# A decoder block over 16 pairs of sequences: the router's work placed between two minima, a reordered prologue, and half of the rotation's additions on VectorE

## The chip, the cores and the metric

One core of a Trainium2 chip. The metric is the device time of one execution in microseconds; lower is better. A core has TensorE (PE, matrix products), VectorE (DVE), ScalarE (ACT), GpSimd (POOL) and SyncE (SP, which here only issues transfers). Each runs its own list of instructions in order, and they meet at semaphores.

## The reference

Inputs are x (32 sequences of 112 tokens, 256 wide) and a context (32 x 375 x 256). Cut to its core:

```python
x = x + self_attention(layernorm(x))        # q, k, v from 16 small 16x16 maps; rotary angles over the
                                            # whole width on q and k; one causal softmax of width 256
x = x + cross_attention(ctx, layernorm(x))  # one head: softmax(qp kp^T / 16) vp, then Wo and bias
h = layernorm(x)
logits = h @ router_w.T + router_b          # 8 experts
e = argmax(logits); p = softmax(logits)[e]
x = x + p * (h @ expert_w[e].T + expert_b[e])
```

All of it is in 32-bit floats.

## The kernel before

**Tiling.** A step handles one pair of sequences (G = 2, NP = 16 pairs), 112 tokens on the partitions. The work of a pair is spread over several steps, so that in step s the engines work on five pairs at once: the first norm of pair s + 3, the self-attention's projections and rotation of s + 2, its softmax and output of s + 1, the cross-attention of s, the router of s - 1, and the row numbers and scatter of s - 2. `steps` runs steps 0 and 1 by themselves, steps 2 to 11 in a loop of two steps per turn, and steps 12 to 17 by themselves. After them come the experts.

**Order.** There is no planner: each engine's order of work is what its own `step` function and its prologue write down, and the engines wait for one another by semaphores that count pairs.

**Names in a step.** On TensorE: `cross_queries` (L412), `ranks` (L455 to L459), `first_scores` (L378), `cross_scores` (L424, into banks 6 and 7), `first_probs_T` (L385), `first_transposes` (L347), `cross_probs_T` (L431), `first_y` (L392), `first_product` (L356), `cross_z` (L441), `first_v` (L368), `cross_transposes` (L401), `cross_out` (L449, into banks 6 and 7 too). `cross_scores` waits until VectorE's `cross_residual` (tile rowx, L877) has read the output of the pair before from those banks (semaphore d_x2).

On VectorE: `cross_residual` (rowx), `router_norm` (statistics st of rowx, L796), `deviation` (std, L823), `first_min` (sm, L840), `route_rows` and `route_row` (rk to pos, L919 to L931), `cross_min` (mnx, L865, once for each sequence), `first_sum` (ri), `norm_means` (mv, L804), `first_residual` (tile x1, shown as x, L854), `cross_sum` (rix), `cross_norm`, `rotate` (tq and tk, L829 and L831: projections times cosine and sine), `router_bias` (lg, L888), `router_max` (mxr, L896), `route` (dif L902, key L906, idx L909, oh L912), `first_norm`.

On GpSimd: `powers` (ve to nm, L1136 to L1141: the inverse deviation of norm 0, 1 or 2), `scatter` (rows to DRAM sorted by expert, L1171), `with_bias` (x1b, L1157), `rotated` (the sums qr and kr that complete the rotation, L1149). On ScalarE: `norm` (h, L638), `first_probs` (p, L694), `cross_probs` (xp, L725), `evacuate` (PSUM to SBUF, L645), `values` (v), `routing` (er, the exponentials of the router's softmax, L718).

**After the steps.** Rows are grouped by expert into 35 tiles of 128, in five turns of seven. Two turns' tables are made early, in step 15 (`early_turns`); the others after step 17 (`other_turns`). For a tile: SyncE loads the rows (er_rows), ScalarE normalises them (eh, L673), TensorE turns them (L518) and multiplies (L527), VectorE adds bias and the residual (ey L1012, eo L1015), GpSimd stores them by row number (L1186). Tiles 0 to 6 stand inside the steps 16 and 17.

**Prologue.** Before step 0, the first two pairs are brought up to where the steps take over, and the weights of the cross-attention are multiplied together (`fold_weights`, L469, and `fold_biases`), as is the router's matrix with the value and output weights (`router_values`, `router_out`).

## Time and profile before

| what | value |
|---|---|
| time, median of 3 runs | 342.91 us (342.32 to 343.01) |
| the profiled execution | 340.42 us, span 338.6 us |
| TensorE busy | 301.7 us, 89% of the span |
| VectorE busy | 241.8 us, 71% |
| GpSimd busy | 199.3 us, 59% |
| ScalarE busy | 182.6 us, 54% |
| mean granted TensorE clock | 0.977 |
| bytes moved | 47.92 MB, mean 142 GB/s |
| chain that ended last, by engine | TensorE 56%, VectorE 22%, issue 10%, DMA 4%, ScalarE 3% |

The span is the time from the first to the last instruction of the profiled execution. A busy share is the time in which an engine had an instruction running. The chain that ended last is followed back from the last instruction, at each step to what released it. In a timeline, a row is one instruction or several alike in succession ("x8"): start, duration, engine, line, what it writes and reads, and in brackets how long the engine sat idle before it and who released it. Rows overlap a little where an engine is pipelined.

### The profile page before, as it was taken

To read this page: it belongs to the slowest core of one execution; us is meant where nothing else is said; L and a number is where in the kernel's file an instruction comes from. 1 tells how busy PE (TensorE), PEld (TensorE's weight loads), DVE (VectorE), ACT (ScalarE), POOL (GpSimd) and SP (SyncE) were. 2 spreads that over 40 slices of the span, in tenths; PEclk is the share of its full clock that TensorE was granted. 3 is DMA by queue.
4 is the path that set the end of the run, shared out by engine and by line. 5 is a ranking of instruction groups with operands and counts; after the bars stand their busy time and mean duration, and the time that the engine had idled before them with its cause. 6 is when DMAs were issued, how large, how long until landed. Compare 5 with 4: busy or idle time off the path is not lost.

```text
span 338.6 us, 7376 instructions
## 1 busy us (share of the span) xinstructions
PE 301.7 (89%) x1850; PEld 255.0 (75%) x1851; DVE 241.8 (71%) x802; ACT 182.6 (54%) x577; POOL 199.3 (59%) x383
## 2 busy tenths in 40 slices
PE   8898999999899989998998999999988876698960
PEld 8786989788787969796978888797967654476750
DVE  1453569797878788796978797987874656777770
ACT  2527565556656655655555556666554355366630
POOL 2641536575665848484757566584833644677772
PEclk9999999999999999999999999999999979799995
DMA  7663686151525333352615151533330054367620
GB/s 273 258 197 130 247 339 211 39 203 57 184 55 184 80 158 115 136 172 77 207 41 204 55 184 55 184 91 152 117 125 3 28 142 136 115 200 204 202 89 16
DMA packets 16279, 47.92 MB, mean 142 GB/s; under 512 B 2712, under 2 KB 11017, under 8 KB 13954
## 3 DMA queue, kind: packets, MB, share of 16 engines
q1 hardware_dynamic: 12322, 37.39, 32.8%
q0 software_dynamic: 3504, 8.96, 7.9%
q10 hardware_dynamic: 432, 1.33, 1.0%
q8 instruction: 8, 0.13, 0.2%
q14 instruction: 13, 0.11, 0.1%
HBM read 38.72 MB, written 9.38 MB: 142 GB/s over the span
## 4 chain that ended last, share of the span: by engine, by line
PE 56%; DVE 22%; issue 10%; DMA 4%; ACT 3%; POOL 2%; DVEq 1%; SPq 1%; POOLq 1%; ACTq 0%
PE bank L424 12%; PE bank L527 7%; PE bank L441 6%; PE bank L449 5%; PE bank L412 5%; DVE lg L888 4%; PE bank L356 4%; DVE st L796 3%; PE bank L392 3%; PE bank L378 3%; PE bank L368 2%; PE bank L347 2%; DMA xs<-in_x 2%; DVE x L854 2%; PE bank L431 2%
## 5 line engine op out<-in xcount | busy, mean ns | idle before, releaser
L1171 POOL DMA_INDIRECT routed_rows<-rowx,pos x32 | 32.0, 999 | 48.9 <-DVE pos L931 40.5
L424 PE MATMUL bank<-cx,qt 128*112 128x375 f32 x128 | 44.0, 486 | 6.6 <-DVE rowx L877 4.5
L441 PE MATMUL bank<-xpT,cx 128*128 128x112 f32 x384 | 45.4, 275 | 0.8 <-DVE x L854 0.8
L441 PEld LDWEIGHTS bank<-xpT,cx 128*128 128x128 f32 x384 | 45.2, 192 | 1.1 <-DVE x L854 1.0
L1136 POOL TENSOR_SCALAR ve<-mv 112x2 f32<-112x2 f32 x48 | 11.1, 231 | 57.3 <-DVE mv L804 56.2
L527 PE MATMUL bank<-wexp,ehT 128*128 x140 | 39.1, 406 | 4.0 <-ACT ehT L682 4.0
L1186 POOL DMA_INDIRECT out<-eo,eid x35 | 34.7, 990 | 13.2 <-issue 7.8
L424 PEld LDWEIGHTS bank<-cx,qt 128*112 128x112 f32 x128 | 21.3, 176 | 22.0 <-issue 8.6
L888 DVE SCALAR_TENSOR_TENSOR lg<-rowx,wrt 112x8 f32<-112x8 f32 x32 | 32.8, 1065 | 0.0
L449 PE MATMUL bank<-wvo,zT 128*112 128x264 f32 x128 | 31.2, 387 | 0.4 <-ACT zT L645 0.4
L638 ACT ACTIVATE h<-xs,nm,rs 112x256 f32<-112x256 f32 x32 | 17.5, 592 | 25.5 <-POOL nm L1141 25.5
L527 PEld LDWEIGHTS bank<-wexp,ehT 128*128 128x128 f32 x140 | 25.6, 203 | 7.4 <-issue 5.0
L854 DVE SCALAR_TENSOR_TENSOR x<-bank,ri,xs 112x264 f32<-112x264 f32 x32 | 14.3, 488 | 22.5 <-issue 19.9
L356 PE MATMUL bank<-h1T,wself 128*128 128x224 f32 x128 | 29.4, 355 | 0.4 <-ACT h1T L645 0.4
L412 PE MATMUL bank<-h2T,wqk 128*128 128x224 f32 x128 | 26.9, 353 | 0.9 <-ACT h2T L645 0.9
L412 PEld LDWEIGHTS bank<-h2T,wqk 128*128 128x128 f32 x128 | 24.2, 190 | 2.3 <-issue 1.1
L645 ACT ACTIVATE zT<-bank 128x224 f32<-128x224 f32 x32 | 11.1, 346 | 27.0 <-PE bank L441 27.0
L673 ACT ACTIVATE eh<-er_rows 128x256 f32<-128x256 f32 x35 | 20.8, 596 | 8.6 <-DMA er_rows<-routed_rows 8.3
L449 PEld LDWEIGHTS bank<-wvo,zT 128*112 128x112 f32 x128 | 21.3, 177 | 5.0 <-ACT zT L645 0.6
L1139 POOL TENSOR_TENSOR rs<-ve,mhalf 112x2 f32<-112x2 f32 x32 | 22.7, 708 | 2.7
L356 PEld LDWEIGHTS bank<-h1T,wself 128*128 128x128 f32 x128 | 23.0, 190 | 1.5 <-issue 0.4
L733 ACT ACTIVATE qt<-bank,bqk 128x224 f32<-128x224 f32 x32 | 14.3, 448 | 17.0 <-PE bank L412 17.0
(146 smaller groups left out, 718.6 us busy)
## 6 DMA issues: line engine op xcount, KB each, us to landing
cx<-in_ctxs SPq DMA_DIRECT2D x16, 1518.0 KB, 6.3
er_rows<-routed_rows SPq DMA_DIRECT2D x35, 130.0 KB, 2.5
xs<-in_x SPq DMA_DIRECT2D x16, 224.0 KB, 2.7
wexp<-in_w_expert SPq DMA_DIRECT2D x1, 2048.0 KB, 9.1
routed_rows<-padt POOLq DMA_DIRECT2D x2, 520.0 KB, 5.9
bexp<-in_b_expert SPq DMA_DIRECT2D x1, 1024.0 KB, 11.0
wfold<-in_w_fold ACTq DMA_DIRECT2D x1, 768.0 KB, 6.1
out<-eo,eid POOLq DMA_INDIRECT x35, 2.7
```

The costliest lines, as they stand in the source:

```text
L356: m = pe.matmul(ps[:, c], wself[:, n, c], h1T[:, c].rearrange("p g t -> p (g t)"), start=True, stop=True)
L412: m = pe.matmul(ps_qt[c].rearrange("p g t -> p (g t)"), wqk[:, n, c * P:(c + 1) * P], h2T[:, n].rearrange("p g t -> p (g t)"), start=(n == ...
L424: m = pe.matmul(ps_xs[g], qt[:, c, g], cx[:, slot, g, NAT + c * S:NAT + (c + 1) * S], start=(c == 1), stop=(c == 0))
L441: m = pe.matmul(ps_z[c][:, g], cx[:, slot, g, n * D + c * P:n * D + (c + 1) * P], xpT[:, g, n], start=(n == 0), stop=(n == ST - 1))
L449: m = pe.matmul(ps_o[g], zT[:, c, g], wvo[:, c], start=(c == 0), stop=(c == HALF - 1))
L527: m = pe.matmul(ps_tile[k][:, D:2 * D], ehT[:, k, c], wexp[:, bass.ds(starts[k] + c * D, D)], start=(c == 0), stop=(c == HALF - 1))
L673: act.activation(eh[:, k], er_rows[:, k, 0:D], ACT.Identity, bias=er_rows[:, k, C_SHIFT:C_SHIFT + 1], scale=er_rows[:, k, C_RSTD:C_RSTD + ...
L854: a = dve.scalar_tensor_tensor(out=x1[:, slot, g], in0=ps_y[g], scalar=ri1[:, g:g + 1], in1=xs[:, slot, g], op0=ALU.mult, op1=ALU.add)
L888: a = dve.scalar_tensor_tensor(out=lg[:, g], in0=rowx[:, slot, g, 0:E], scalar=row[:, slot, g, C_RSTD:C_RSTD + 1], in1=wrt[0:T, (2 * HALF ...
L1139: pool.tensor_tensor(rs[n, slot][:, :], ve[n][:, :], mhalf[0:T, :], ALU.pow).then_inc(g_pow[n], 1)
L1171: pool.indirect_dma_start(out=scratch, out_offset=bass.IndirectOffsetOnAxis(ap=pos[:, slot, g:g + 1].bitcast(U32), axis=0), in_=row[:, slo ...
L1186: pool.indirect_dma_start(out=out_rows, out_offset=bass.IndirectOffsetOnAxis(ap=eid[:, k:k + 1], axis=0), in_=eo[:, k], in_offset=None, bo ...
```

## The change

Four things are moved or given to another engine; no value that is computed changes.

1. In a step, VectorE's `router_bias`, `router_max` and the first part of `route` (dif) stand between the two calls of `cross_min`, and the rest of `route`, now `route_key` (key, idx, oh), behind the second. They stood behind the rotation. For this the third norm's `norm_means` stands directly behind `router_norm`, its `powers` on GpSimd ahead of the scatter, and ScalarE's `routing` behind the second `cross_probs`.
2. kr, the keys' half of the rotation's sums, is computed on VectorE directly behind `rotate` (`rotated_keys`); qr stays on GpSimd.
3. In the prologue the second load of x stands ahead of the rest of the constants, w_fold is loaded by SyncE in place of ScalarE, and the norm and transposes of pair 1 stand ahead of the router's values; `router_out` stands behind `first_probs_T`.
4. In step 16 the router's work of pair 15 stands ahead of the expert tiles on VectorE, and behind tile 1 on ScalarE.

```diff
--- before.py
+++ after.py
@@ -249,7 +249,7 @@
         d_st = [sem(f"d_st{n}") for n in range(3)]
         d_mv = [sem(f"d_mv{n}") for n in range(3)]
 
-        g_const, g_q, g_k, g_x1b, g_id = (sem(n) for n in "g_const g_q g_k g_x1b g_id".split())
+        g_const, g_q, d_kr, g_x1b, g_id = (sem(n) for n in "g_const g_q d_kr g_x1b g_id".split())
 
         d_gate, g_gate, pe_warm = sem("d_gate"), sem("g_gate"), sem("pe_warm")
         g_ve = [sem(f"g_ve{n}") for n in range(3)]
@@ -278,6 +278,11 @@
             return nc.values_load_multi_w_load_instructions(
                 tab[0:1, bass.ds(turn * TW, RING)], engines=(engine,), min_val=0, max_val=most,
                 skip_runtime_bounds_check_because="experts are clamped to E - 1, and a tile ends with its region at most")[1]
+
+        def rotated_part(eng, t, dst, done):
+            for c in range(HALF):
+                a = eng.tensor_tensor(dst[:, c].rearrange("p g t -> p (g t)"), t[:, 0, c], t[:, 1, 1 - c], ALU.add)
+            a.then_inc(done, 1)
 
         block = stack.enter_context(nc.Block())
 
@@ -306,8 +311,9 @@
             load_x(0, 0)
             sp.dma_start(cst[:, 0:K_COS], consts[:, 0:K_COS]).then_inc(l_ident, 16)
             sp.dma_start(wrt[:, :], w_router).then_inc(l_router, 16)
+            load_x(1, 1)
             sp.dma_start(cst[:, K_COS:], consts[:, K_COS:]).then_inc(l_cst, 16)
-            load_x(1, 1)
+            sp.dma_start(wfold[:, :, :, :].rearrange("p a c m -> p (a c m)"), w_fold).then_inc(l_fold, 16)
             sp.dma_start(wout[:, :, :].rearrange("p c m -> p (c m)"), w_out).then_inc(l_out, 16)
             sp.dma_start(bfold[:, :], b_fold).then_inc(l_bfold, 16)
             sp.dma_start(bout[:, :], b_out.to_broadcast([T, DX])).then_inc(l_bout, 16)
@@ -371,7 +377,7 @@
 
             def first_scores(p):
                 wait(pe, g_q, p + 1)
-                wait(pe, g_k, p + 1)
+                wait(pe, d_kr, p + 1)
                 wait(pe, d_min1, p * G)
                 for g in range(G):
                     for c in range(HALF):
@@ -599,16 +605,16 @@
             pe.wait_ge(a_self, 1)
             first_product(0, 0)
             first_product(0, 1)
+            first_transposes(1)
             pe.wait_ge(a_vr, 1)
             first_v(0)
-            first_transposes(1)
             pe.wait_ge(l_fold, 16)
             fold_weights(0)
             first_scores(0)
             first_product(1, 0)
             first_product(1, 1)
+            first_probs_T(0)
             router_out()
-            first_probs_T(0)
             first_y(0)
             pe.wait_ge(a_fold, 1)
             pe.wait_ge(a_wor, 1)
@@ -627,7 +633,6 @@
         def _(act):
             act.dma_start(wself[:, :, :, :].rearrange("p a c m -> p (a c m)"), w_self).then_inc(l_self, 16)
             act.dma_start(wval[:, :, :].rearrange("p c m -> p (c m)"), w_value).then_inc(l_value, 16)
-            act.dma_start(wfold[:, :, :, :].rearrange("p a c m -> p (a c m)"), w_fold).then_inc(l_fold, 16)
             act.wait_ge(l_self, 16)
             act.activation(wself[:, 0], wself[:, 0], ACT.Copy, scale=-SCALE).then_inc(a_self, 1)
 
@@ -738,6 +743,8 @@
                         tile_norm(0, n)
                     for n in range(4):
                         tile(0, n)
+                        if n == 1:
+                            routing(s - 1)
                 if isinstance(s, int) and s == NP + 1:
                     tile(0, 6)
                 if live(s + 1):
@@ -750,6 +757,9 @@
                     evacuate(h1T[:, :, :, :], ps_T, pe_h1T, s + 3, pe_v, s + 2, a_h1T)
                 if live(s):
                     cross_probs(s, 1)
+                if live(s - 1) and not (isinstance(s, int) and s == NP):
+                    routing(s - 1)
+                if live(s):
                     for g in range(G):
                         evacuate(xpT[:, g], ps_xpT[g], pe_xpT, s * G + g + 1, pe_z, s * HALF, a_xpT)
                     evacuate(zT[:, 0], ps_z[0], pe_z, s * HALF + 1, pe_o, s, a_z)
@@ -761,16 +771,14 @@
                     values(s + 2, k)
                 if live(s + 1):
                     evacuate(h2T[:, :, :, :], ps_T, pe_h2T, s + 2, pe_qt, (s + 1) * HALF, a_h2T)
-                if live(s - 1):
-                    routing(s - 1)
                 if isinstance(s, int) and s == NP:
                     tile(0, 4)
                     tile(0, 5)
 
             norm(0, 0, 0, h1, lambda g: xs[:, 0, g, E:], a_h1, pe_h1T)
             evacuate(h1T[:, :, :, :], ps_T, pe_h1T, 1, pe_v, 0, a_h1T)
+            norm(1, 0, 1, h1, lambda g: xs[:, 1, g, E:], a_h1, pe_h1T)
             router_values()
-            norm(1, 0, 1, h1, lambda g: xs[:, 1, g, E:], a_h1, pe_h1T)
             values(0, 0)
             evacuate(h1T[:, :, :, :], ps_T, pe_h1T, 2, pe_v, 1, a_h1T)
             fold_queries()
@@ -823,13 +831,18 @@
                 dve.reciprocal(std[:, slot], rs[0, slot][:, :]).then_inc(d_std, 1)
 
             def rotate(p, n):
-                ps, t, ready, used, done = ((ps_q, tq, pe_q, g_q, d_tq), (ps_k, tk, pe_k, g_k, d_tk))[n]
+                ps, t, ready, used, done = ((ps_q, tq, pe_q, g_q, d_tq), (ps_k, tk, pe_k, d_kr, d_tk))[n]
                 wait(dve, ready, p + 1)
                 wait(dve, used, p)
                 dve.tensor_tensor(t[:, 0].rearrange("p c (g t) -> p (c g) t", g=G), ps.rearrange("p c (g t) -> p (c g) t", g=G),
                                   cos, ALU.mult)
                 dve.tensor_tensor(t[:, 1].rearrange("p c (g t) -> p c g t", g=G), ps.rearrange("p c (g t) -> p c g t", g=G),
                                   sin, ALU.mult).then_inc(done, 1)
+
+            def rotated_keys(p):
+                wait(dve, d_tk, p + 1)
+                wait(dve, pe_s, p)
+                rotated_part(dve, tk, kr, d_kr)
 
             def first_min(p):
                 for g in range(G):
@@ -901,8 +914,9 @@
                 wait(dve, a_er, p * G)
                 dve.tensor_tensor(dif[:, :, :], lg[:, :, :], mxr[:, :, :].to_broadcast([T, G, E]), ALU.subtract
                                   ).then_inc(d_dif, 1)
+
+            def route_key(p):
                 dve.wait_ge(d_dif, p + 1)
-
                 dve.scalar_tensor_tensor(out=key[:, :, :], in0=dif[:, :, :], scalar=0.0, in1=falling,
                                          op0=ALU.is_ge, op1=ALU.mult).then_inc(d_key, 1)
                 dve.wait_ge(d_key, p + 1)
@@ -1036,12 +1050,11 @@
 
                     cross_residual(s - 1, 1 - k, 16 + (half - 1 + k) * 16 * G)
                     router_norm(s - 1, 1 - k)
+                    norm_means(s - 1, 2)
                 if live(s + 2):
                     deviation(s + 2, k)
                 if live(s + 1):
                     first_min(s + 1)
-                if isinstance(s, int) and s == NP:
-                    norm_means(s - 1, 2)
                 if live(s - 2):
                     route_rows(s - 2, k)
                     route_row(s - 2, k)
@@ -1049,10 +1062,14 @@
                     cross_min(s, 0)
                 if live(s + 1):
                     first_sum(s + 1)
+                if live(s - 1):
+                    router_bias(s - 1, 1 - k)
+                    router_max(s - 1)
+                    route(s - 1)
                 if live(s):
                     cross_min(s, 1)
-                if live(s - 1) and not (isinstance(s, int) and s == NP):
-                    norm_means(s - 1, 2)
+                if live(s - 1):
+                    route_key(s - 1)
                 if live(s + 1):
                     first_residual(s + 1, 1 - k)
                 if live(s):
@@ -1065,16 +1082,13 @@
                 if live(s + 2):
                     rotate(s + 2, 0)
                     rotate(s + 2, 1)
+                    rotated_keys(s + 2)
                 if isinstance(s, int) and s == NP:
                     dve.wait_ge(d_tab, EARLY_TURNS)
                     dve.wait_ge(l_bexp, 16)
                     starts.extend(table(tab_b, 0, mybir.EngineType.DVE, (E - 1) * D))
                     for n in range(4):
                         tile(0, n, 16, starts)
-                if live(s - 1):
-                    router_bias(s - 1, 1 - k)
-                    router_max(s - 1)
-                    route(s - 1)
                 if live(s + 3):
                     first_norm(s + 3, 1 - k, (half + k) * 16 + 32)
                     norm_means(s + 3, 0)
@@ -1083,18 +1097,20 @@
 
             first_norm(0, 0, 16)
             norm_means(0, 0)
-            centred_router()
             dve.wait_ge(d_mv[0], 1)
             first_norm(1, 1, 16)
             norm_means(1, 0)
+            centred_router()
             own_constants()
             deviation(0, 0)
+            deviation(1, 1)
             rotate(0, 0)
             rotate(0, 1)
-            deviation(1, 1)
+            rotated_keys(0)
             first_min(0)
             rotate(1, 0)
             rotate(1, 1)
+            rotated_keys(1)
             first_sum(0)
             first_residual(0, 0)
             cross_norm(0, 0)
@@ -1142,13 +1158,9 @@
                                    ).then_inc(g_rs[n], 1)
 
             def rotated(p):
-                for t, dst, ready, done in ((tq, qr, d_tq, g_q), (tk, kr, d_tk, g_k)):
-                    wait(pool, ready, p + 1)
-                    wait(pool, pe_s, p)
-                    for c in range(HALF):
-                        a = pool.tensor_tensor(dst[:, c].rearrange("p g t -> p (g t)"), t[:, 0, c], t[:, 1, 1 - c],
-                                               ALU.add)
-                    a.then_inc(done, 1)
+                wait(pool, d_tq, p + 1)
+                wait(pool, pe_s, p)
+                rotated_part(pool, tq, qr, g_q)
 
             def with_bias(p, slot):
                 wait(pool, d_x1, p + 1)
@@ -1191,13 +1203,11 @@
             def step(s, k, half):
                 if live(s + 2):
                     powers(s + 2, 0, k)
-                if isinstance(s, int) and s == NP:
+                if live(s - 1):
                     powers(s - 1, 2, 1 - k)
                 if live(s - 2):
 
                     scatter(s - 2, k, 16 + (half - 1) * 16 * G)
-                if live(s - 1) and not (isinstance(s, int) and s == NP):
-                    powers(s - 1, 2, 1 - k)
                 if live(s + 1):
                     powers(s + 1, 1, 1 - k)
                 if live(s):
@@ -1213,7 +1223,8 @@
             powers(0, 0, 0)
             pool.wait_ge(g_rs[0], 1)
             powers(1, 0, 1)
-            rotated(0)
+            pool.wait_ge(d_tq, 1)
+            rotated_part(pool, tq, qr, g_q)
             padding_rows(0)
             padding_rows(1)
             rotated(1)
```

## Rows read from the trace of the kernel before

**Rows 1.** Chain of waits by time: start us, us, what; steps 2, 12, 14.

```profile
59.85 2.77 PE bank L424 x8
...
217.18 2.75 PE bank L424 x8
...
247.94 2.52 PE bank L424 x8
```

**Rows 2.** TensorE's timeline, steps 7 to 9: start, us, instruction, idle before, releaser.

```profile
138.56 2.77 PE L424 MATMUL bank<-cx,qt 128*112 128x375 f32 x8 [0.30 <-issue]
...
144.13 0.45 PE L431 MATMUL bank<-cst,xp 112*128 112x112 f32 x3
...
152.76 1.02 PE L378 MATMUL bank<-kr,qr 128*112 128x112 f32 x8
154.73 2.77 PE L424 MATMUL bank<-cx,qt 128*112 128x375 f32 x8 [0.96 <-DVE rowx L877]
...
168.76 1.02 PE L378 MATMUL bank<-kr,qr 128*112 128x112 f32 x8
170.09 2.77 PE L424 MATMUL bank<-cx,qt 128*112 128x375 f32 x8 [0.32 <-issue]
```

**Rows 3.** TensorE's timeline, step 1 to 2.

```profile
44.45 2.69 PE L424 MATMUL bank<-cx,qt 128*112 128x375 f32 x8
...
58.22 1.02 PE L378 MATMUL bank<-kr,qr 128*112 128x112 f32 x8
```

**Rows 4.** VectorE's timeline, step 7 to 8.

```profile
140.79 0.54 DVE L865 TENSOR_REDUCE mnx<-bank 112x1 f32<-112x375 f32 x1
...
141.36 0.55 DVE L865 TENSOR_REDUCE mnx<-bank 112x1 f32<-112x375 f32 x1
...
143.63 0.89 DVE L854 SCALAR_TENSOR_TENSOR x<-bank,ri,xs 112x264 f32<-112x264 f32 x2 [1.56 <-issue]
...
145.50 0.25 DVE L804 BATCH_NORM_AGGREGATE mv<-st 112x2 f32<-112x6 f32 x2 [0.18 <-DVE st L796]
...
147.76 2.44 DVE L888 SCALAR_TENSOR_TENSOR lg<-rowx,wrt 112x8 f32<-112x8 f32 x2
...
151.68 0.18 DVE L912 TENSOR_TENSOR oh<-cst,idx 112x16 bf16<-112x16 f32 x1
...
153.50 0.89 DVE L877 SCALAR_TENSOR_TENSOR rowx<-bank,rix,x1b 112x264 f32<-112x264 f32 x2 [0.51 <-issue]
...
155.44 0.27 DVE L840 CUSTOM_DVE_ANT_0 sm<-bank,cst 112x112 f32<-112x112 f32 x1 [0.20 <-issue]
```

**Rows 5.** VectorE's timeline, a window inside the row lg.

```profile
148.18 2.02 DVE L888 SCALAR_TENSOR_TENSOR lg<-rowx,wrt 112x8 f32<-112x8 f32 x1
```

**Rows 6.** GpSimd's timeline, step 7.

```profile
144.20 0.23 POOL L1136 TENSOR_SCALAR ve<-mv 112x2 f32<-112x2 f32 x1
...
145.59 0.19 POOL L1141 TENSOR_TENSOR rowx<-rowx,nmean 112x2 f32<-112x2 f32 x1
...
147.49 1.45 POOL L1157 TENSOR_TENSOR x1b<-x,bvo 112x264 f32<-112x264 f32 x2
...
150.13 1.28 POOL L1149 TENSOR_TENSOR kr<-tk 128x224 f32<-128x224 f32 x2
```

**Rows 7.** VectorE's timeline, the routing of the last pair in the tail.

```profile
281.65 0.36 DVE L888 SCALAR_TENSOR_TENSOR lg<-rowx,wrt 112x8 f32<-112x8 f32 x2
```

**Rows 8.** GpSimd's timeline, beside rows 7.

```profile
281.81 0.97 POOL L1186 DMA_INDIRECT out<-eo,eid  x1 [0.30 <-DVE eo L1015]
```

**Rows 9.** The chain of waits in order of time, in the prologue.

```profile
2.62 6.78 DMA xs<-in_x
```

**Rows 10.** TensorE's timeline, in the prologue.

```profile
13.62 0.73 PE L347 MATMUL bank<-cst,h 112*128 112x112 f32 x4 [0.51 <-ACT h L638]
```

**Rows 11.** VectorE's timeline, step 15.

```profile
264.27 0.55 DVE L865 TENSOR_REDUCE mnx<-bank 112x1 f32<-112x375 f32 x1 [0.71 <-ACT xp L725]
```

**Rows 12.** TensorE's timeline, in the tail.

```profile
283.83 1.13 PE L527 MATMUL bank<-wexp,ehT 128*128 x4 [2.96 <-ACT ehT L682]
```

## The prediction

> **What bounds the kernel now.** I read the page's busy shares first: TensorE 89%, VectorE 71%, GpSimd 59%. TensorE is nearly full, but a share over the whole span hides which wait ends last in a step, so next came the chain of waits. It shows one scores product of the cross attention (L424) per step, and gives the pace: step 2 begins at 59.85, step 12 at 217.18, step 14 at 247.94 [rows 1]. Ten steps of the loop take 157.33 us, 31.47 a pair. Then TensorE's timeline: between L378 and L424 it idles, and the row at 154.73 names its releaser, VectorE's rowx (L877) [rows 2]. L424 writes the bank that rowx reads. L378 started at 152.76 and holds TensorE some 0.9, so L424 could have started at 153.65 and lost 1.1 there; the other step of the pair (L378 at 168.76, L424 at 170.09) lost some 0.4. Without both, the pair 138.56 to 170.09 would be 31.53 - 1.5 = 30.0.
>
> A second bound from the same engine: in step 1, where the products run back to back, L424 to L378 is 58.22 - 44.45 = 13.77 [rows 3], against 152.76 - 138.56 = 14.20 in the loop [rows 2]. So TensorE alone could do a step in some 14.65 at best.
>
> VectorE's timeline says why rowx is late. It runs without a pause from x (L854, 143.63) to the end of rowx (153.50 + 0.89 = 154.39): 10.76 us [rows 4]. The routing of the last pair takes 147.76 to 151.86 of that (lg to oh), 4.0 us without the overlap with its neighbours, for seven tiny instructions. The two lg instructions are 2.44; one alone is 2.02 [rows 5], and it ends just as GpSimd's run of x1b and qr ends (x1b from 147.49, kr from 150.13) [rows 6]. The same pair of lg in the tail is 0.36, beside a GpSimd DMA_INDIRECT [rows 7, 8]. So here lg is held by GpSimd's additions, not by its own work.
>
> **Part 1: the routing leaves this stretch.** That takes 4.0 us off the way from x to rowx. What is late next is the new work at the same place: kr, two additions of 224 columns. Nothing shows them on VectorE. From below: a product of 448 columns takes 0.53 from one to the next (mv at 145.50 to lg at 147.76 holds four such) [rows 4], so 0.6 for both with nothing in the way. From above: they stand where lg stood and also read two SBUF tiles, so they may be held as long, until GpSimd's run ends, now one addition pair (kr) shorter: 2.44 + 0.6 = 3.0. I take 2.5, nearer to the upper end, because lg is the row at the very place. The way from x to rowx's end becomes 10.76 - 4.0 + 2.5 = 9.3 (8.8 where the loop's back edge, some 0.5 before rowx at 153.50, doesn't fall); bounds 7.4 and 9.8.
>
> The Trainium skill (SBUF — State Buffer, Who interferes with whom) says that a VectorE instruction with two SBUF inputs and a GpSimd instruction that reads SBUF shut each other out for a whole instruction. It speaks against putting kr on VectorE; taken strictly it would let kr in after one GpSimd instruction each, 0.7 + 0.7 + 0.6 = 2.0, and the sum would change by under 0.3. The row of 2.02 is longer than one instruction of the run, so the trace agrees on the lock but not on its length.
>
> Is 9.3 short enough? TensorE, from x's start, is ready for L424 at 153.65 - 143.63 = 10.0. So rowx ends 0.7 to 1.2 before it, and L424 no longer waits.
>
> **Part 2: what comes behind rowx.** TensorE's L385, directly behind L424 (2.6), needs the softmax of the next pair. Now sm starts 1.05 after rowx's end (154.39 to 155.44) [rows 4], and L385, 1.9 after sm, finds its input just ready. The norm_means of the routing's norm (0.25 and the 0.18 wait for the statistics) come ahead of sm: + 0.4, so L385 can start 3.4 after rowx's end. That is covered if rowx ends 0.8 before L424's start; 0.7 in the edge step leaves 0.1 open, and the upper bound 9.8 would leave 0.6 there. As a ring for the edge step: L385 to x 2.4, x to rowx 9.3, rowx to L385 3.4, together 15.1 against TensorE's 15.0. So VectorE and TensorE come out level, and the pair stays at 30.0 to 30.1.
>
> **Part 3: the routing between the minima.** VectorE's first minimum is at 140.79, the second at 141.36, and x waits until 143.63 [rows 4]: 1.56 idle behind the one mv. The two lg at 0.36 together [rows 7] and five more at 0.2 each are 1.35. They need the powers of GpSimd, 144.20 to 145.78, so 1.58 [rows 6], which stand directly behind the other powers; mv is 1.2 after rowx, and the powers end some 3.1 after it, where the first minimum has ended too (3.2). So lg runs at 2.5 after L424's start, the second minimum at 3.4 instead of 2.8. What waits for it: ScalarE's second xp, and TensorE's L431 at 144.13, 5.57 after L424 [rows 2]; xp is done at 4.8, cover 0.8. ScalarE's two er (0.5) come behind that xp and ahead of xpT, which L441 wants at 6.5: done at 5.7. Queued behind the waiting lg on VectorE: second minimum, key, idx, oh, x. oh ends 4.6 after L424, x starts at 5.0. This is tight but free. GpSimd's scatter starts 0.7 later, and its powers for x are wanted only at 7.2. Cost 0; without the cover, 0.6 a step.
>
> So a pair takes 30.0 (bounds 29.3 and 30.8). Ten steps: 150.0 instead of 157.33: **-7.3**. Steps 12 and 13 (217.18 to 247.94, 30.76) become 30.1: **-0.6**. Step 1, 44.45 to 59.85, 15.40, becomes 14.9: **-0.5**.
>
> **Part 4: prologue.** TensorE idles 0.51 before the transposes of pair 1 at 13.62, on ScalarE's h [rows 10]. Behind that h stands GpSimd, and behind it the second xs, which took 6.78 from issue to landing [rows 9]. Ahead of it or beside it in the queues stood wfold's 768 KB and the constants' 292 KB, half of the 2.1 MB that had moved by then. Now xs goes first and lands 1.5 to 2.5 earlier; the idle 0.51 goes. wfold moves from ScalarE's queue, third, to SP's, behind the constants; the bytes ahead of it are the same, so it lands near 9.4, long before the folded weights want it at some 13.5. The later loads (wout, the biases, the first context) are each one issue (0.5) later on SP, and are wanted late. router_out behind first_probs_T covers ScalarE's copy of p1T: 0.3. kr on VectorE stands where TensorE still folds weights, so it costs nothing; without that cover, up to 0.6. centred_router behind the norm of pair 1 would hold router_values, and so L356, by some 0.5 if xs didn't come earlier. I take **-0.8**, bounds -1.3 and +0.5.
>
> **Part 5: drain and tail.** In step 15 the routing of pair 14 stands ahead of the second minimum at 264.27 [rows 11], and there its GpSimd powers are the late ones: rowx ends there some 3.4 before that minimum, the powers' results come 3.1 after rowx, and lg, mxr and dif take 0.75. **+0.5**, because the tables behind it start the loads of rows. Then the gain: TensorE idles 2.96 before the product of tile 4 at 283.83, its input held by ScalarE [rows 12]. In ScalarE's order the er of pair 15 stand ahead of that tile, and VectorE computes their dif behind four tiles of its own. Now dif comes ahead of those tiles, which wait for TensorE anyway. The idle time goes, and with it ranks, the last tables, the loads and GpSimd's stores that end the kernel all come earlier by 2.96. Net **-2.5**, bounds -3.2 and 0.
>
> **The sum.** -7.3 - 0.6 - 0.5 - 0.8 - 2.5 = -11.7. The profiled execution took 340.42 (span 338.6, so 1.8 lies around it, left as it is) and becomes 328.7. It lies 2.5 below the median of 342.91, and the median becomes **331.2**.
>
> **Rivals.**
> A. VectorE's ring stays the bound: kr is held 3.0, GpSimd's qr is held by kr, and p1 comes late behind the added mv; a step is 15.35. For it: the row of 2.02 and the small margin of part 2. Against: 4 us of routing are gone from the stretch. Ten steps are 153.5, so -3.8; steps 1, 12 and 13 -0.4 together; the ends as above: -7.5, 335.4.
> B. Prologue and tail give nothing, the loop as forecast: -8.4, 334.5. For it: both ends hang on transfers and on other engines' queues; against: the idle 2.96 has a named releaser.
> C. Slower. Place: lg between the minima meets GpSimd's scatter. If the two lg take their old 2.44 there and dif 0.2 more, the second minimum comes 2.3 later, L431 waits 1.5 in each of some 12 steps, and a step is 16.5 against 15.73: + 9.2 - 0.8 - 2.5 = + 5.9, 348.8. It decides once the second minimum is more than 1.8 later than I put it. Against: lg at 281.65 is 0.36 while a DMA_INDIRECT runs from 281.81 [rows 7, 8].
> D. The moved work doesn't do what it says: the powers aren't ready between the minima, lg stalls there by what it saved later, and the pace stays at 15.7. With the gains of the ends 339.6, without them no change. Against: the powers' 1.58 fits ahead of the first minimum's end.
>
> The Trainium skill (same page and section) infers that descriptor generation uses only the write side of the shared ports, so it would not hold lg; the trace agrees (0.36).
>
> **How the numbers follow.** The forecast has 0.54 (own range 328.0 to 333.5), A 0.20, B 0.13, C 0.07, D 0.06, half of it without the ends. The range has to reach A and B and their spread: 328.0 to 337.0 leaves out C, D and a little below. A change of under 0.2% (0.7 us) can't be told from none here. Faster: forecast, A, B and half of D, 0.90; same: the other half of D, 0.03; slower: C, 0.07.
>
> **What would show it.** L424's idle time before it gone, and no name of rowx there; step starts 15.0 apart; kr on VectorE at 0.6 to 3.0 for two; lg at 0.35 for two; L431 without idle; L527 of tile 4 without the 2.96. I would be wrong if L385 or L431 shows a new wait of a microsecond, if lg stays long beside DMA_INDIRECT, or if x starts later than 5.1 after L424.

## The result

324.39 us (median of 4 runs, 324.31 to 324.66) against 342.62 for the kernel before, run again beside it (341.67 to 343.01): ratio 0.9473, interval 0.9452 to 0.9495. The forecast had the direction and not the size: 331.2 (328.0 to 337.0), so the change brought 18.2 us where 11.7 were forecast, and the time lies under the range.

The profiled execution took 324.34 us, span 322.3, granted clock 0.976 (before 0.977). Its busy table: engine, busy us, share of the span, instructions.

```profile
span 322.3 us, 7380 instructions
PE 295.3 (92%) x1850; PEld 254.0 (79%) x1851; DVE 228.3 (71%) x834; ACT 182.7 (57%) x577; POOL 183.3 (57%) x351
```

The chain of waits after, around the start of step 2, and its rows at steps 12 and 14 (start, us, what). L430 is the L424 of before, L384 the L378. They answer [rows 1].

```profile
57.41 0.88 PE bank L384 x8
58.29 2.52 PE bank L430 x8
60.81 0.20 PE bank L391 x2
...
204.57 1.58 PE bank L430 x5
...
233.82 2.21 PE bank L430 x7
```

In the first stretch all of it is TensorE now, product after product. TensorE's timeline after, step 8, which answers [rows 2]:

```profile
145.03 1.02 PE L384 MATMUL bank<-kr,qr 128*112 128x112 f32 x8
145.88 2.69 PE L430 MATMUL bank<-cx,qt 128*112 128x375 f32 x8
148.41 0.35 PE L391 MATMUL bank<-cst,p 112*112 112x112 f32 x2
148.60 0.64 PE L353 MATMUL bank<-cst,h 112*128 112x112 f32 x4
149.08 0.45 PE L437 MATMUL bank<-cst,xp 112*128 112x112 f32 x3
149.37 1.08 PE L398 MATMUL bank<-v,p1T 112*112 112x264 f32 x4
150.29 0.92 PE L362 MATMUL bank<-h1T,wself 128*128 128x224 f32 x4
```

No idle stands in it, and the next step's cross scores start at 160.53: 14.65 later. All ten steps of the loop take 14.61 to 14.65. VectorE's timeline of the same stretch, which answers [rows 4]:

```profile
148.18 0.34 DVE L901 SCALAR_TENSOR_TENSOR lg<-rowx,wrt 112x8 f32<-112x8 f32 x2
...
149.36 0.16 DVE L920 SCALAR_TENSOR_TENSOR key<-dif,cst 112x16 f32<-112x16 f32 x1
...
150.56 0.89 DVE L867 SCALAR_TENSOR_TENSOR x<-bank,ri,xs 112x264 f32<-112x264 f32 x2 [0.63 <-PE bank L398]
...
154.80 1.48 DVE L284 TENSOR_TENSOR kr<-tk 128x224 f32<-128x224 f32 x2
...
158.28 0.89 DVE L890 SCALAR_TENSOR_TENSOR rowx<-bank,rix,x1b 112x264 f32<-112x264 f32 x2 [0.89 <-issue]
...
160.98 0.27 DVE L853 CUSTOM_DVE_ANT_0 sm<-bank,cst 112x112 f32<-112x112 f32 x1 [0.54 <-PE bank L384]
```

It now waits ahead of x, rowx and sm (0.63, 0.89, 0.54). Before, it never waited for TensorE between x and rowx, only for its own statistics (0.18, twice) and, in every second step, at the loop's back edge (0.51 ahead of rowx). The two lg are 0.34, the two kr 1.48.

Where the time went, from the starts of the cross scores and of the tail's products. All numbers are us; forecast and measured are changes of the two profiled executions.

| stretch | before | after | forecast | measured |
|---|---|---|---|---|
| start to step 1 | 44.45 | 43.45 | -0.8 | -1.00 |
| step 1 | 15.40 | 14.67 | -0.5 | -0.73 |
| ten steps of the loop | 157.33 | 146.29 | -7.3 | -11.04 |
| steps 12 to 14 | 44.30 | 42.95 | -0.6 | -1.35 |
| step 15 to the tail's first tile transpose | 11.61 | 12.86 | +0.5 | +1.25 |
| from there to the last store's issue | 58.58 | 55.14 | -3.0 | -3.44 |
| after it | 6.93 | 6.94 | 0 | 0 |
| sum | | | -11.7 | -16.3 |

The remaining 2 us of the 18.2 are in the baseline: the profiled execution of before lay 2.2 under the median of 342.62, that of after on its own. The two rows of the tail compare one execution with one. The stretch from the first tile transpose to the last store's issue, 55.14 here, took 56.32 and 58.57 in two other executions of the changed kernel, so its -3.44 is uncertain by about as much; the steps of the loop are the same to 0.05 in all of them.

### The profile page after: what moved, and what is told of

Its sections match the earlier page's. It is cut to its first block, busy times and chain, and to the rows that moved or that the text cites. A ratio compares the mean times of both kernels' runs of the same rounds, so it can differ in the third digit from the quotient of the medians.

```text
span 322.3 us, 7380 instructions
## 1 busy us (share of the span) xinstructions
PE 295.3 (92%) x1850; PEld 254.0 (79%) x1851; DVE 228.3 (71%) x834; ACT 182.7 (57%) x577; POOL 183.3 (57%) x351
## 4 chain that ended last, share of the span: by engine, by line
PE 82%; DVE 6%; issue 3%; ACT 2%; DMA 2%; POOL 1%; POOLq 1%; SPq 1%; DVEq 0%; ACTq 0%
PE bank L430 12%; PE bank L447 12%; PE bank L455 8%; PE bank L533 8%; PE bank L362 7%; PE bank L418 7%; PE bank L374 5%; PE bank L398 5%; PE bank L384 4%; PE bank L437 3%; PE bank L353 2%; PE bank L598 2%; PE bank L524 2%; PE bank L407 2%; DMA er_rows<-routed_rows 2%
## 5 line engine op out<-in xcount | busy, mean ns | idle before, releaser
L430 PE MATMUL bank<-cx,qt 128*112 128x375 f32 x128 | 43.0, 479 | 0.0
L430 PEld LDWEIGHTS bank<-cx,qt 128*112 128x112 f32 x128 | 21.3, 177 | 13.4 <-ACT qt L738 0.2
L890 DVE SCALAR_TENSOR_TENSOR rowx<-bank,rix,x1b 112x264 f32<-112x264 f32 x32 | 14.3, 488 | 19.9 <-PE bank L455 15.5
L284 POOL TENSOR_TENSOR qr<-tq 128x224 f32<-128x224 f32 x32 | 22.5, 723 | 5.3 <-DVE tq L839 5.3
L1169 POOL TENSOR_TENSOR x1b<-x,bvo 112x264 f32<-112x264 f32 x32 | 25.3, 807 | 0.0
```

The source lines that it names most:

```text
L284: a = eng.tensor_tensor(dst[:, c].rearrange("p g t -> p (g t)"), t[:, 0, c], t[:, 1, 1 - c], ALU.add)
L430: m = pe.matmul(ps_xs[g], qt[:, c, g], cx[:, slot, g, NAT + c * S:NAT + (c + 1) * S], start=(c == 1), stop=(c == 0))
L1169: a = pool.tensor_tensor(x1b[:, slot, g], x1[:, slot, g], bvo[:, :], ALU.add)
```

## The experiments

Each kernel ran beside the kernel before, and a ratio is to those runs. The pieces of code are cut down to what differs, with remarks put in; where a part stands alone, "+" adds it to the kernel before and "-" takes the others out of the changed kernel. Kernels of one group ran on the same chip. The chips' runs of before had medians 342.66 (first group), 343.16 (second) and 341.88 (third).

### First group: one part of the change at a time

**Part 1 alone** (router's work between the minima; kr on GpSimd, prologue and step 16 as before).

```diff
-                    rotated_keys(s + 2)            # and GpSimd's rotated() does kr again
...
-            first_transposes(1)                    # prologue, and step 16's order, as before
```

> The kernel before with one part of the change: in each step the routing stands between the two minima, with its norm_means, powers and exponentials; kr stays on GpSimd, prologue and step 16 as before. Theory 1 (VectorE's ring x, rowx, sm, p1 bounds the kernel before at two places of a step, ahead of the cross scores and, hidden in TensorE's busy time, behind them at the weight load of the transposes of p; 4 us less in the stretch free both): a step falls to 14.64 like in the changed kernel, so 11.0 for the ten steps of the loop, 1.4 for steps 12 and 13, 0.7 for step 1, less up to 1.3 in step 15: 342.6 - 11.9 = 330.7 (329.5 to 332). Theory 2 (only the wait for the bank counts, and the further 0.35 a step comes from kr leaving GpSimd, which then answers earlier): a step is 15.0, 342.6 - 8.0 = 334.6.

Measured: 329.69 (328.85 to 331.11), ratio 0.9627, interval 0.9558 to 0.9696. The loop takes 146.27, the whole gain of the changed kernel's loop. VectorE's timeline of this kernel, the row that ended its ring:

```profile
160.39 0.89 DVE L911 SCALAR_TENSOR_TENSOR rowx<-bank,rix,x1b 112x264 f32<-112x264 f32 x2 [2.41 <-PE bank L463]
```

Against the changed kernel's 0.89, VectorE has 2.4 us to spare ahead of rowx. The ring is open by this part alone, and the steps are 14.61 to 14.65 as in the changed kernel.

**Part 2 alone** (kr on VectorE, all else as before).

```diff
+                    rotated_keys(s + 2)            # behind rotate(); GpSimd does qr alone
```

> The kernel before with one part of the change: kr is added on VectorE directly behind the rotation; the routing stays behind it. Theory 1 (the ring): kr takes up the time in which lg was held, lg then runs against a shorter run of GpSimd; the stretch from x to rowx is 10.76 - 4.0 + 1.5 for kr and 1.3 to 2.6 for the routing, 9.6 to 10.9, so 0 to 1.0 less a step: 332 to 343, most likely 338. Theory 2 (kr leaving GpSimd is worth 0.35 a step by itself): at least 4.5 less, below 338, and the hidden part of the step gone while rowx is still the releaser ahead of the cross scores.

Measured: 338.79 (338.03 to 339.36), ratio 0.9882, interval 0.9816 to 0.9948. The loop takes 154.12: -3.2. Its VectorE and TensorE:

```profile
147.69 1.47 DVE L288 TENSOR_TENSOR kr<-tk 128x224 f32<-128x224 f32 x2
149.09 1.24 DVE L922 SCALAR_TENSOR_TENSOR lg<-rowx,wrt 112x8 f32<-112x8 f32 x2
```

```profile
152.57 1.02 PE L392 MATMUL bank<-kr,qr 128*112 128x112 f32 x8
154.22 2.77 PE L438 MATMUL bank<-cx,qt 128*112 128x375 f32 x8 [0.63 <-DVE rowx L911]
```

kr stands where lg stood and takes 1.47. lg, behind it, falls from 2.44 to 1.24 [rows 4]: it starts 1.5 later behind x, and only qr is left of GpSimd's run, which ends at 150.30. rowx is still late, by 0.63 where it was 0.96 [rows 2]. The gain of the loop is all ahead of the cross scores. Over its ten steps the time from the first scores (L378 of before) to the cross scores (L424), beyond the 0.85 that it takes without a wait, falls from 7.5 to 4.2. What the steps lose behind the cross scores, 3.5 before, stays at 3.6.

**The prologue alone.**

```diff
+            load_x(1, 1)                           # ahead of the rest of the constants
             sp.dma_start(cst[:, K_COS:], consts[:, K_COS:]).then_inc(l_cst, 16)
...
+            first_transposes(1)                    # ahead of first_v(0)
```

> The kernel before with the prologue's part alone (order of loads, transposes and norm of pair 1 ahead of the router's values, router_out behind the transposes of p). By the traces the first cross scores start 1.0 earlier in the changed kernel (30.14 to 29.14). If that is the prologue's own: 342.6 - 1.0 = 341.6 (341.2 to 342.0). If part of it is kr on VectorE: 342.6 - 0.5.

Measured: 341.28 (10 runs, 337.99 to 342.19), ratio 0.9944, interval 0.9908 to 0.9981. Step 0 starts at 30.59, in the three siblings of this group with the old prologue at 31.05, 31.32 and 31.64. The loop stays at 157.36. On other chips the kernel before has it at 30.14 and the changed kernel at 28.78, 29.14 and 29.56, so the gain is of the size of what one kernel varies by.

**Step 16's order alone.**

```diff
+                        if n == 1:
+                            routing(s - 1)         # ScalarE, behind tile 1; VectorE: ahead of the tiles
```

> The kernel before with the part in step 16 alone: VectorE routes pair 15 ahead of the expert tiles, ScalarE's exponentials stand behind tile 1. By the traces, from the first tile's transposes to the product of tile 4 the changed kernel takes 7.93 instead of 10.74, and 0.6 less behind that. If this is the own worth of the part: 342.6 - 2.8 to 3.4, so 339.5. If the gain is lost behind it, where GpSimd's stores stand 1.28 apart: no change, 342.6.

Measured: 339.92 (10 runs, 338.92 to 340.82), ratio 0.9919, interval 0.9887 to 0.995. Its TensorE at the tiles, which answers [rows 12]:

```profile
281.69 1.03 PE L541 MATMUL bank<-wexp,ehT 128*128 x4
```

The 2.96 ahead of tile 4 are gone. From the first tile transpose to that product it takes 8.00, against 10.74 before.

Alone, the four bring 13.0, 3.9, 1.4 and 2.7: 21.0 together, against 16.9 to 18.2 for all at once in the three comparisons of the changed kernel. The surplus is near the 3.2 that part 2 has in the loop only as long as part 1 is not there.

### Second group: kr's price, a wait put back, and step 15

**The changed kernel again**, as the yardstick.

> The changed kernel as it is, to stand beside the others of this chip: 324.4 (324.0 to 324.8).

Measured: 325.38 (325.33 to 328.18), ratio 0.9492, interval 0.9417 to 0.9567, which is 1.0 above what was expected. In its profiled run of 328.18 the steps are the same 14.61 to 14.65; the tail from tile 4 on is 3 us longer. What differs between these two executions of one kernel is the tail with its stores, not the steps.

**kr back on GpSimd, the rest of the change kept.**

```diff
-                    rotated_keys(s + 2)
+                    rotated_part(pool, tk, kr, d_kr)   # on GpSimd, in rotated()
```

> The changed kernel with kr back on GpSimd, all else as changed. Theory 1 (the ring): VectorE's stretch loses kr's 1.5 and has more slack, GpSimd's next powers start some 1.0 later and have slack too: TensorE alone bounds, a step stays 14.64: 324.4 (324 to 325), and kr on VectorE was worth nothing. Theory 2 (kr leaving GpSimd is worth 0.35 a step): 324.4 + 0.35 x 13 = 329.

Measured: 326.87 (325.3 to 328.18), ratio 0.9528, interval 0.9444 to 0.9612, and steps of 14.61 to 14.65, loop 146.26. In the loop kr's move is worth 0.0. The median lies 1.5 above that of the changed kernel beside it, but the runs of both reach from 325.3 to 328.18; that kr is worth something outside the loop isn't shown.

**A wait put back ahead of rowx**: one reduction of 1536 columns (1.72 us).

```diff
+                if live(s - 1):
+                    dve.tensor_reduce(idle[:, 0:6], cst[0:T, K_COS:K_COS + D].rearrange("t (a d) -> t a d", a=1
+                                      ).to_broadcast([T, 6, D]), AX.X, ALU.add)
```

> The changed kernel with one reduction of 1536 columns on VectorE ahead of rowx in each step, into a tile that nobody reads: some 1.75 us of delay, of which 0.9 fall into VectorE's present wait for the output products. Rowx then ends about 0.1 before the cross scores could be late, so TensorE does not wait ahead of them. Theory 1 (the ring has a second place behind the cross scores): sm starts 0.5 to 0.7 later than now, the transposes of p have a slack of some 0.5, so 0 to 0.3 a step, 324.4 + 2 (324.4 to 328), and it shows at the weight load of the transposes of p. Theory 2 (only the wait ahead of the cross scores counts): 324.4.

Measured: 331.58 (331.43 to 332.3), ratio 0.9666, interval 0.959 to 0.9742; loop 151.53, steps of 15.54 and 14.75 in turn. Its TensorE, step 6:

```profile
119.52 2.76 PE L439 MATMUL bank<-cx,qt 128*112 128x375 f32 x8
122.64 0.40 PE L400 MATMUL bank<-cst,p 112*112 112x112 f32 x2 [0.37 <-ACT p L716]
122.89 0.67 PE L362 MATMUL bank<-cst,h 112*128 112x112 f32 x4
123.52 0.51 PE L446 MATMUL bank<-cst,xp 112*128 112x112 f32 x3
```

This was more than I expected (328 at most), at the place that theory 1 named. The cross scores (L439) don't wait at all. rowx delays sm behind it, sm ScalarE's exponentials p, and TensorE's transposes of p (L400, the L385 of before) come late. That the cross scores' wait for rowx is the only price of a late rowx falls with it.

**x1b of pair 15 moved ahead of step 15 on GpSimd.**

```diff
+                if isinstance(s, int) and s == NP - 1:
+                    with_bias(s, k)                # at the head of the step
...
-                    with_bias(s, k)                # behind the scatter
```

> The changed kernel with GpSimd's x1b of pair 15 moved to the head of step 15 (it stood behind the powers and the scatter). In the changed kernel's trace three tiny table instructions of VectorE (cum, w, w) take 0.63, 0.66, 0.62 instead of 0.16 while GpSimd does that x1b. Theory 1 (an instruction of VectorE with two SBUF inputs is held while GpSimd's addition runs): they take 0.16 each, the tables and the first tile come 1.3 earlier: 324.4 - 1.3 = 323.1. Theory 2 (they are slow by themselves, or what follows waits for the scatter instead): 324.4.

Measured: 325.34 (324.14 to 326.5), ratio 0.9493, interval 0.9411 to 0.9575; from step 15's cross scores to the first tile transpose 11.65 in place of 12.86. The trace shows the gain, the time beside its yardstick (325.38) doesn't. So it was run again with more runs, below.

### Third group: the hidden wait, and step 15 once more

**The changed kernel once more**, beside the next one.

> The changed kernel again, as the yardstick for the run beside it: 324.3 to 325.4 us, steps of 14.61 to 14.65 us.

Measured: 324.99 (324.43 to 327.93), ratio 0.9516, interval 0.9471 to 0.9561.

**x1b ahead of step 15, again.** The kernel of the second group; the "keys' bias" of the next text is this x1b.

> The changed kernel with one GpSimd operation moved (the second half of the keys' bias of pair 15 ahead of step 15), which in its profiled execution took 1.2 us out of step 15 (11.65 us from its cross scores to the first tile transpose, against 12.86). If step 15 is on the chain to the end, this kernel takes 1.2 us less than the changed kernel run beside it (323.1 to 324.2). Rival: the stores at the end are set by the output queue and not by the last product, and the gain is lost there: no difference (within 0.4 us).

Measured: 324.82 (324.35 to 327.71), ratio to before 0.9514 against 0.9516 for the changed kernel beside it. No difference beyond the scatter of the runs, though the trace has the gain again: 11.54 against 12.92. VectorE's tables in step 15, first of the changed kernel:

```profile
252.26 0.63 DVE L966 TENSOR_TENSOR_SCAN cum<-cst,til 1x8 f32<-1x8 f32 x1
252.92 0.67 DVE L1000 SCALAR_TENSOR_TENSOR w<-cum,cst 1x8 f32<-1x8 f32 x1
253.62 0.60 DVE L1002 SCALAR_TENSOR_TENSOR w<-til,w 1x8 f32<-1x8 f32 x1
...
257.79 0.89 DVE L890 SCALAR_TENSOR_TENSOR rowx<-bank,rix,x1b 112x264 f32<-112x264 f32 x2 [1.09 <-PE bank L455]
```

and then with x1b out of the way:

```profile
252.31 0.16 DVE L987 TENSOR_TENSOR_SCAN cum<-cst,til 1x8 f32<-1x8 f32 x1
252.51 0.15 DVE L1021 SCALAR_TENSOR_TENSOR w<-cum,cst 1x8 f32<-1x8 f32 x1
252.69 0.15 DVE L1023 SCALAR_TENSOR_TENSOR w<-til,w 1x8 f32<-1x8 f32 x1
...
257.84 0.89 DVE L911 SCALAR_TENSOR_TENSOR rowx<-bank,rix,x1b 112x264 f32<-112x264 f32 x2 [2.51 <-PE bank L463]
```

Three instructions of 0.15 take 0.6 to 0.67 each beside x1b: the 1.4 us of step 15. But rowx of pair 15 starts at the same time in both, since it waits for TensorE, and with it the router's work of that pair, the first tile's residual behind it, and GpSimd's first store (266.34 and 266.39). The tiles' products run 1.2 earlier, and TensorE then waits 1.15 for tile 5. So the rival's end came true, "no difference". The traces put it down to the router's work and not to the output queue as the rival said; no run moved that work to show it.

**A wait put behind rowx and ahead of sm**, where the cross scores can't feel it: a reduction of 768 or of 1280 columns (0.93 and 1.47 us).

```diff
+                if live(s + 1):
+                    dve.tensor_reduce(idle[:, 0:3], cst[0:T, K_COS:K_COS + D].rearrange("t (a d) -> t a d", a=1
+                                      ).to_broadcast([T, 3, D]), AX.X, ALU.add)       # 5 in the other kernel
```

> The changed kernel with one more VectorE reduction over 768 columns (0.96 us by the rate of the 1536-column one) in each step, behind rowx and ahead of sm, so that the cross scores' weights are not late and only what hangs on sm is: the exponentials and the values' weight loads behind them. VectorE waits 0.37 to 0.54 us ahead of sm now, which absorbs the first part; what is left, 0.4 to 0.6 us, reaches the weight load of L385. Theory 1 (a step is also lengthened by a late weight load, mostly without a visible idle of TensorE): a step grows by 0.1 to 0.35 us, the weight load's wait for ScalarE grows, and no idle stands ahead of the cross scores. Theory 2 (the step is set by the cross scores' weights alone): the steps stay at 14.63 us.

> The same with a reduction over 1280 columns (1.49 us by the rate of the 1536-column one): sm is late by 0.95 to 1.1 us. Theory 1: a step grows by 0.5 to 0.8 us, now with a visible idle of TensorE ahead of the values' product, and none ahead of the cross scores. Theory 2: the steps stay at 14.63 us, unless VectorE has become the bound of the step, which its rows would show by no idle left ahead of rowx.

Measured (one run each): 326.86, steps of 14.81 and 14.61 in turn; 334.43, steps of 15.35 and 14.99 in turn. The first sm came later by less than I expected: 0.21 and 0.39 with 768 columns, 0.75 and 0.92 with 1280. So one step of each pair stayed as it was with 768. TensorE with 768 columns, in the step that grew by 0.19 (PEld is a weight load; it is shown for the transposes of p alone):

```profile
148.58 0.26 PEld L400 LDWEIGHTS bank<-cst,p 112*112 112x112 f32 x2 [0.33 <-ACT p L716]
...
146.18 2.69 PE L439 MATMUL bank<-cx,qt 128*112 128x375 f32 x8
148.71 0.36 PE L400 MATMUL bank<-cst,p 112*112 112x112 f32 x2
148.90 0.64 PE L362 MATMUL bank<-cst,h 112*128 112x112 f32 x4
149.46 0.51 PE L446 MATMUL bank<-cst,xp 112*128 112x112 f32 x3
149.80 0.44 PE L407 MATMUL bank<-v,p1T 112*112 112x264 f32 x1
```

and the kernel before, the step behind the row 154.73 of [rows 2]:

```profile
157.21 0.27 PEld L385 LDWEIGHTS bank<-cst,p 112*112 112x112 f32 x2 [0.32 <-ACT p L694]
...
157.34 0.35 PE L385 MATMUL bank<-cst,p 112*112 112x112 f32 x2
157.53 0.64 PE L347 MATMUL bank<-cst,h 112*128 112x112 f32 x4
158.09 0.51 PE L431 MATMUL bank<-cst,xp 112*128 112x112 f32 x3
158.43 1.11 PE L392 MATMUL bank<-v,p1T 112*112 112x264 f32 x4
```

It is the same pattern. No product has an idle in brackets, but from the transposes of h to those of xp it is 0.56 in both (0.48 after the change), and then 0.34 (0.29). The hidden wait stands at the weight load, 0.32 and 0.33. The view of the waits between 60 and 200 us (who waited for whom: us, times, longest) has it too, here of the kernel before:

```profile
PEld bank L424 <- issue: 7.3, 9, 1.2
...
PE bank L424 <- DVE rowx L877: 4.5, 5, 1.0
PEld bank L385 <- ACT p L694: 3.9, 9, 0.6
...
PE bank L424 <- issue: 1.3, 4, 0.3
```

The two of PE are the visible waits, and the first is that of the same products' weight loads; none of the three is left after the change. The remaining one is the weight load of L385 waiting for the exponentials; after the change it is

```profile
PEld bank L391 <- issue: 1.7, 10, 0.2
PEld bank L391 <- ACT p L699: 0.6, 4, 0.2
```

and with 1280 columns put in

```profile
PEld bank L400 <- ACT p L716: 7.1, 10, 0.9
...
PE bank L400 <- ACT p L716: 1.3, 5, 0.3
```

The transposes of xp, which also hang on VectorE, wait for their input once in this stretch, 0.2, both before and with 1280 columns; they are not what the steps lose. Nor is it ScalarE's h, which stands ahead of p and comes late as well. In all these kernels p starts 0.03 to 0.04 (in every second step 0.17 to 0.18) after VectorE has written the minimum of the second sm, and so follows sm.

Against each other, by step of the loop: how late behind the start of the cross scores the second sm starts, and the weight load of the transposes of p; and by how much the step is longer than 14.63, without the visible idle ahead of the cross scores.

| kernel, step | second sm | weight load | step longer by |
|---|---|---|---|
| changed | 0.85 to 0.88 | 2.21 to 2.24 | 0 |
| 768 columns | 0.86; 1.05 | 2.21; 2.40 | 0; 0.19 |
| 1536 columns ahead of rowx | 1.16; 1.77 | 2.38; 3.12 | 0.12; 0.90 |
| before, steps 4 and 2 | 1.05; 1.41 | 2.40; 2.77 | 0.18; 0.54 |
| before, steps 8 and 7 | 1.12; 1.46 | 2.48; 2.68 | 0.25; 0.42 |
| 1280 columns | 1.40; 1.58 | 2.61; 2.94 | 0.36; 0.70 |

Taken by the start of the weight load, the steps of before fall into line with the ones in which only a wait was put in: 0.18 at 2.40, where 768 columns give 0.19; 0.42 and 0.54 at 2.68 and 2.77, between the 0.36 at 2.61 and the 0.70 at 2.94 of 1280 columns. One step of another kernel leaves the line, step 12 with 1536 columns (0.41 at 2.34, outside the loop); why is open. The rival, a step set by the cross scores' weights alone, falls: with 1280 columns those never wait, and VectorE still idles 0.9 ahead of rowx, but the loop takes 151.67.

## Why the prediction was wrong in size

**The bound.** That rowx, late through the routing behind the rotation, set the pace: right. Part 1 alone opened the ring.

**The loop, -7.3 forecast, -11.04 measured: the step that failed.** The prediction took the idle that stands ahead of L424, 1.5 of a pair, off 31.53, got 30.0, and put what a late VectorE costs behind L424 at nothing. The visible part was right. Measured from start to start (L378 to L424 1.97 and 1.33 in steps 7 and 8, against 0.85 without a wait) and added up over the ten steps it is 7.5. The other 3.5 is lost between L424 and L378, where a step takes 13.96 to 14.32 in place of 13.78, and no idle of a product shows it: the same late VectorE made sm late, and sm the weight load of L385. The numbers for it were at hand. From L424 to L378 it is 14.20 in the loop and 13.77 in step 1 [rows 2, 3], and 0.43 is what step 7 lost inside TensorE's busy stretch. The prediction read 14.65 out of that as what TensorE could do "at best", and then reckoned on with 15.0; the steps are 14.63. And part 2 says that L385 "finds its input just ready". That is the product's row; its weight load at 157.21 had already waited 0.32.

**Why it didn't take that end.** Part 2 held the ring at 15.1 and so let TensorE's 15.0 stand. Its terms: kr at 2.5, measured 1.48. x to the end of rowx at 9.3, of it measured 8.61 (150.56 to 159.17), and 0.89 of that is VectorE waiting for TensorE, so the work is 7.7. The lower bound 7.4 was nearer. kr was put near lg's 2.44 "because lg is the row at the very place", and with an upper bound by which it is held until GpSimd's run ends. It is not held that long: in the changed kernel kr starts at 154.80, GpSimd's x1b and qr run until 157.43, and the two kr are done at 156.28, 0.74 each. Why the second lg of before took 2.02 beside the same x1b and qr is open. The price of kr came out near neither end of 0.6 to 3.0, and in the loop it doesn't count at all: with 0.89 to spare it is covered, and with kr on GpSimd the steps are the same.

**Steps 1 and 12 to 14.** -0.5 and -0.6 forecast, -0.73 and -1.35 measured: the steps are 14.6 and not 15. In step 1 all of it was visible (0.78 ahead of L424, nothing behind it). In steps 12 and 13 it is the same missing term as in the loop, 1.0 behind L424 and 0.35 ahead of it.

**Part 3, between the minima.** As forecast: lg for two 0.34, no idle at xp's transposes, x 4.7 behind the cross scores (150.56 - 145.88). Cost 0. Rival C's meeting of lg with the scatter did not take place: in the loop lg is done before the scatter's DMA_INDIRECT starts (148.52 and 148.77), and key, which runs inside it, takes 0.16.

**Prologue.** -0.8 forecast, -1.00 in the pair of profiled executions, and 1.4 by time when alone (interval 0.6 to 3.2). The transposes of pair 1 stand at 12.09 without an idle, where they stood at 13.62 behind 0.51, as forecast. The direction of the time is shown, its size isn't.

**Drain and tail.** -2.5 forecast. Measured from step 15 to the last store it is -2.19, by terms +1.25 and -3.44, the second of them uncertain as said above; step 16's order alone brought 2.7 by time (interval 1.7 to 3.9). The +0.5 had the wrong reason. It was put down to late powers; what came was x1b over the tables (0.6 where they take 0.15). Taking it away gained nothing that shows; by the traces the first store follows the router's work of the last pair, which doesn't move. TensorE's 2.96 ahead of tile 4 is gone, as forecast:

```profile
268.15 1.03 PE L533 MATMUL bank<-wexp,ehT 128*128 x4
```

**The offset.** The prediction added 2.5 because the profiled execution of before lay 2.5 under its median. After the change that distance was 0. Runs of one kernel can lie 3 us apart here (changed kernel 324.43 to 327.93, before 340.78 to 345.04 on one chip). In the changed kernel this is in the tail with its stores: from tile 4 to the last of them 47.2 in one execution and 50.6 in another. Of the miss of 6.8, 4.6 is the sum in the span and 2.2 this offset, less 0.2 outside the span.

**The range.** Its low end, 328.0, held neither the pair's own bound of 29.3 to the end (-3.5 more: 327.7) nor the offset. Both lay on the low side.

**Rivals.** A (VectorE's ring stays the bound) and D (no effect) are refuted by the loop, B (the ends give nothing) by the prologue and step 16 alone, C (slower) by part 1 alone, which is faster.

What stays open: how the 3 us of the tail's stores come and go, what sets how long VectorE's additions are held beside GpSimd's, and whether the 1.2 that step 15 could give back would show if the router's work of pair 15 came earlier too. None of this was tried.

## What to carry to other kernels

When a late input delays one product of TensorE, compare from start to start with a stretch of the same products that had no wait, and take the whole difference: the idle in brackets is only the part at that product, and weight loads that wait (PEld in the waits view) lose time that counts as busy in the products' rows. The best stretch of the engine that is the bound, here step 1, is a better forecast for a ring that opens wide than the present pace less the visible idle. And what another engine's run costs an instruction is not to be taken over from its predecessor at the same place: beside the same x1b and qr the second lg took 2.02 and each kr 0.74. Where such a price is uncertain, ask first whether it counts; here a wait of 0.89 covered all of it.

## What the runs showed of the hardware

- A weight load that is late by some 0.2 us (2.40 behind the cross scores in place of 2.21, with 768 columns) lengthens the step by 0.19 with no idle in any row of a product; late by 0.7 (2.94, with 1280), it costs 0.70, of which 0.25 is shown as idle.
- Two additions of 224 columns on VectorE take 0.81 in the prologue, where only the last 0.26 of GpSimd's qr lies beside them, and 1.48 beside x1b and qr in the loop. The prologue's row:

```profile
13.79 0.81 DVE L284 TENSOR_TENSOR kr<-tk 128x224 f32<-128x224 f32 x2
```

The Trainium skill (SBUF — State Buffer, Who interferes with whom) has a VectorE instruction with two SBUF inputs contend with a GpSimd instruction that reads SBUF, under an exclusive lock. For kr and for the three table instructions (0.6 to 0.67 each, near the half of x1b's 1.45) the traces agree with such a lock held for one instruction at a time; the second lg of before, 2.02, lasted over more than one instruction of GpSimd's run.
- Inside a DMA_INDIRECT of GpSimd two lg take 0.36 in the tail (part 1 alone, at 269.69, the DMA_INDIRECT from 269.58 to 270.65), and key takes 0.16 in the loop of the changed kernel, where it took 0.58 beside kr before. Such a DMA_INDIRECT doesn't hold these VectorE instructions with two SBUF inputs.
